# Six of the twelve stack transfers issued by GpSimd instead of SyncE in a vision-transformer tower

## Chip, cores and metric

The kernel runs on all 8 cores of one Trainium2 chip. Each core works on its own 8 of the 64 images and the cores exchange nothing. The time is that of the slowest core, in device microseconds (us).

## What is computed

The reference cuts each 3x224x224 image into 196 patches, projects each to 192 features, adds a class token and a position table (197 tokens), and then runs two attention blocks and an MLP:

```python
h = tok(x)                                  # [64, 197, 192]
h = h + attn(layernorm(h))                  # 12 heads of 16: relu(1 + s + s*s/2) / row sum
n = layernorm(h)
x1 = n + branch_attention(layernorm(n))     # 12 heads of 16: softmax(s)
h = h + x1 + branch_mlp(layernorm(x1))      # 192 -> 768 -> 192, gelu
```

Half of the images use the full branch and half a sum of three channel-masked ones. All arithmetic is float32 or float32 split into a rounded part and a remainder.

## The kernel before

Each core takes its 8 images as 4 pairs (0 to 3). A pair passes through embedding, the first attention ("a"), the second attention ("b") and the MLP. The work is cut into named steps, and one hand-written string of letters (`MERGE`) merges the steps of all pairs into one list. **Every engine walks this same list** and does its own part of each step, so the list fixes the order on each engine's queue: SyncE's (SP) in `sync_step`, GpSimd's (POOL) in `pool_step`, and so on. An engine that waits on a semaphore holds up all that stands behind it in its own queue.

The step in question is `stack`. After the `qk` steps, the queries and keys of a pair lie in four tiles, `qk_hi` and `qk_lo` (rounded part and remainder), by feature in partitions. The stack step copies them, SBUF to SBUF, into `q_st` and `k_st`, each of six column tiles, in which every fourth partition holds hi, hi, lo (queries) or hi, lo, hi (keys) of one feature, so that one matmul makes all three products. One transfer (L709) moves 32 partitions of 1188 float32 to tiles 0 to 2, or to tiles 3 to 5, of one stack, 148.5 KB. There are twelve in a step: `b2 = 0` moves tiles 0 to 2 (three to `q_st`, three to `k_st`) and `b2 = 1` tiles 3 to 5. Each half has a semaphore of its own, `stack_in_x0` and `stack_in_x1`. The step happens eight times: four pairs, attentions a and b.

The readers are TensorE's 12 score steps of an attention (for b there are 12 `max` steps ahead of them, which find each row's maximum, VectorE's `neg_max`, L1084). Steps 0 to 3 read tiles 0 and 1, steps 4 to 7 tiles 2 and 3, steps 8 to 11 tiles 4 and 5, so that the sixth step is the first to need the second half:

```python
g, i, hp = n // 4, (n // 2) % 2, n % 2      # unit(n): tile = 2 * g + hp
stacked = f"stack_in_{x}{unit(n)[3] // 3}"
pe.wait_ge(sem[stacked], ...)
```

In b a further SP step, `mrow` (L723), moves the transposed maxima into `q_st_b` before the scores may start. The rest of SP's queue is the loading of images (L684) and weights (L551), the copies for the MLP (L717) and the stores (L694). POOL's queue holds small steps: `rstd` (L947, a power of the variance, for which VectorE's normalisation `xn`, L1036, waits), the residual sum (L966), `y` (L958, L971) and the sums ahead of the MLP (L976, L979). POOL issues no transfer.

Of the kernel before, what the change touches and what calls it, by code (L numbers as in the profile page):

```python
# [35 lines left out]
def small(p):  # L36
    return SET_OF[p] == "s"
# [394 lines left out]
def build(nc, I, out):  # L432
    f32, f32r = mybir.dt.float32, mybir.dt.float32r
    ALU, ACT, AX = mybir.AluOpType, mybir.ActivationFunctionType, mybir.AxisListType
    plan = Schedule(*order())
    with ExitStack() as ctx:
        def sb(name, shape, dt=f32):
            return ctx.enter_context(nc.sbuf_tensor(name, shape, dt))
# [24 lines left out]
        qk_hi = {x: sb(f"qk_hi_{x}", [128, 3, TP]) for x in "ab"}  # L463
        qk_lo = {x: sb(f"qk_lo_{x}", [128, 3, TP]) for x in "ab"}
        q_st = {x: sb(f"q_st_{x}", [128, 6, TP], f32r) for x in "ab"}
        k_st = {x: sb(f"k_st_{x}", [128, 6, TP], f32r) for x in "ab"}
# [3 lines left out]
        h = [sb(f"h_{s}", [T, 4, D]) for s in range(H_SLOTS)]  # L470
# [28 lines left out]
        sem = {n: ctx.enter_context(nc.semaphore(n)) for n in sorted(plan.end)}  # L499
# [4 lines left out]
        stacks_clear = ctx.enter_context(nc.semaphore("stacks_clear"))  # L504
# [30 lines left out]
        def wait_prepared(eng, task):  # L535

            eng.wait_ge(sem["setup_done"], plan.upto("setup_done", (0, "w", task, 0)))
# [109 lines left out]
        def wait_read(eng, steps):  # L647

            last = {}
            for st in sorted(steps, key=plan.pos.get):  # L650
                last[plan.turn[st]] = st
            for t, st in last.items():
                eng.wait_ge(sem[f"bank_read{t}"], plan.upto(f"bank_read{t}", st))
# [7 lines left out]
        def wait_xn(eng, step, i):  # L661
# [4 lines left out]
            else:  # L666
                eng.wait_ge(sem["xn_ready"], plan.upto("xn_ready", (p, x, "norm", n // 4), i + 1))

        def sync_step(sp, step):
            p, x, what, n = step  # L670
            if x == "l":
                setup_sync(sp, step)
            if what == "img":
                b = 2 * p + n

                if b >= IMG_SLOTS:
                    q, m = divmod(b - IMG_SLOTS, 2)
                    sp.wait_ge(sem["tok_made"], plan.upto("tok_made", (q, "a", "tok", 2 * m + 1)))
                for k in range(IMG_PARTS):
                    part = slice(k * DC // IMG_PARTS, (k + 1) * DC // IMG_PARTS)  # L680
                    if b == 0:

                        sp.dma_start(w_tok[:, part, :], I["w_tok"][:, part, :]).then_inc(first_in[k], 16)
                    sp.dma_start(img[b % IMG_SLOTS][:, part, :], I["x"][b, :, part, :])\  # L684
                        .then_inc(sem[f"img_in{b % IMG_SLOTS}"] if b else first_in[k], 16)
                if b == 0:
                    sp.dma_start(pos[:, :, :], I["pos"]).then_inc(pos_in, 16)
                    sp.dma_start(ident[:, :], I["ident"]).then_inc(ident_in, 16)
            if what == "out":

                for i in range(2):
                    wait_read(sp, [(p, "b", "fback", i)])
                    for u in range(2):
                        sp.dma_start(out[2 * p + i, u * T:u * T + T - u, :], y[p % Y_SLOTS][0:T - u, 2 * i + u, :])\  # L694
                            .then_inc(sem[f"out_done{p % Y_SLOTS}"], 16)
            if what == "stack":

                wait_read(sp, [(p, x, "qk", 2)])
                if p == 0:
                    sp.wait_ge(stacks_clear, 4)  # L700
                else:
                    t = plan.turn[(p - 1, x, "score", 11)]
                    sp.wait_ge(sem[f"bank_full{t}"], plan.upto(f"bank_full{t}", (p - 1, x, "score", 11)))
                for b2 in range(2):
                    for side, dst, kinds in ((0, q_st, "hhl"), (1, k_st, "hlh")):
                        for g, kind in enumerate(kinds):
                            src = (qk_hi if kind == "h" else qk_lo)[x]
                            r = 64 * side + 32 * b2
                            sp.dma_start(dst[x][g:128:4, 3 * b2:3 * b2 + 3, :].bitcast(f32), src[r:r + 32, :, :])\  # L709
                                .then_inc(sem[f"stack_in_{x}{b2}"], 16)  # L710
            if what == "copies":

                sp.wait_ge(sem["hi_ready"], plan.upto("hi_ready", (p, "b", "xT", 5)))
                sp.wait_ge(sem["hi_ready"], plan.upto("hi_ready", (p, "b", "xT", 4)))
                moves = [((0, 1), (64, 1)), ((32, 2), (96, 2)), ((0, 2), (0, 3))] + ([] if small(p) else [((96, 1), (32, 3))])
                for (to, c), (at, k) in moves:
                    sp.dma_start(x_mlp[to:to + 32, c, :].bitcast(f32), x_mlp[at:at + 32, k, :].bitcast(f32))\  # L717
                        .then_inc(sem["copies_in"], 16)
            if what == "mrow":

                wait_read(sp, [step])
                for e in range(2):
                    sp.dma_start(q_st["b"][64 * e + 63:64 * e + 64, :, :].bitcast(f32),  # L723
                                 max_rows[6 * e:6 * e + 6, :]).then_inc(sem["mrow_in"], 16)
# [212 lines left out]
        def pool_step(pool, step):  # L937
            p, x, what, n = step
            if x in "lw":
                return  # L940
            hp, yp = h[p % H_SLOTS], y[p % Y_SLOTS]
            if what == "stats" and n % 2:

                pool.wait_ge(sem["var_ready"], plan.upto("var_ready", step))
                k = (x, n // 2)
                first = 0 if k == ("b", 0) else 1
                nc.gpsimd.tensor_tensor(rstd[k][:, first:2, :], ve[k][:, first:2, :],  # L947
                                        neg_half[:, 4 * first:8].rearrange("p (a b) -> p a b", b=4), ALU.pow).then_inc(sem["rstd_ready"], 1)
            if (x, what, n) == ("b", "norm", 0):

                pool.wait_ge(sem["rstd_ready"], plan.upto("rstd_ready", (p, "b", "stats", 1)))
                if p >= Y_SLOTS:

                    name = f"out_done{p % Y_SLOTS}"
                    pool.wait_ge(sem[name], plan.upto(name, (p - Y_SLOTS, "b", "out", 0)))
                k = ("b", 0)
                for tt in range(4):
                    ins = nc.gpsimd.tensor_scalar(yp[:, tt, :], hp[:, tt, :], mv[k][:, tt, 0:1], rstd[k][:, 0, tt:tt + 1],  # L958
                                                  ALU.subtract, ALU.mult)
                ins.then_inc(sem["y_ready"], 1)  # L960
            if what == "residual":

                pool.wait_ge(sem["xn_ready"], plan.upto("xn_ready", (p, "a", "norm", 0)))
                if p == 0:
                    wait_prepared(pool, "const")
                nc.gpsimd.tensor_tensor(hp[:, :, :], hp[:, :, :], const_out["a"][:, :].unsqueeze(1).to_broadcast([T, 4, D]),  # L966
                                        ALU.add).then_inc(sem["hb_ready"], 1)
            if what == "const":

                pool.wait_ge(sem["y_ready"], plan.upto("y_ready", (p, "b", "norm", 0)))  # L970
                nc.gpsimd.tensor_tensor(yp[:, :, :], yp[:, :, :], const_out[SET_OF[p]][:, :].unsqueeze(1).to_broadcast([T, 4, D]),  # L971
                                        ALU.add).then_inc(sem["yb_ready"], 1)
            if what == "sum":

                pool.wait_ge(sem["xn_ready"], plan.upto("xn_ready", (p, "b", "norm", 1)))
                nc.gpsimd.tensor_tensor(yp[:, :, :], yp[:, :, :], hp[:, :, :], ALU.add).then_inc(sem["f_half"], 1)  # L976

                pool.wait_ge(sem["f_half"], plan.upto("f_half", step))
                nc.gpsimd.tensor_tensor(yp[:, :, :], yp[:, :, :], const_fc2[SET_OF[p]][:, :].unsqueeze(1).to_broadcast([T, 4, D]),  # L979
                                        ALU.add).then_inc(sem["f_ready"], 1)  # L980
# [138 lines left out]
        with nc.Block() as block:  # L1119
            @block.sync  # L1120
            def _(sp):
                for step in plan.steps:
                    sync_step(sp, step)

                for k in range(Y_SLOTS):
                    sp.wait_ge(sem[f"out_done{k}"], plan.end[f"out_done{k}"])
# [114 lines left out]
```

## Time and profile before

| | us |
|---|---|
| median of 3 runs | 347.68 (347.31 to 348.37) |
| profiled execution, its own time | 346.32 |
| its slowest core's span (core 3) | 344.5 |
| spans of the 8 cores | 340.9 to 344.5 |
| TensorE busy | 291.5 (85%) |
| VectorE busy | 211.0 (61%) |
| ScalarE busy | 166.5 (48%) |
| GpSimd busy | 73.5 (21%) |

The profile is one execution, seen on its slowest core. The 346.32 us are the span and some 1.8 us around it. Issuing a transfer is not counted as busy time of an engine, so SP's work shows only in the timeline of its queue.

### The profile page before, as it was taken

Reading aid. Unit: us, or ns where it says so; the run is one execution under the profiler, and the core shown is the slowest. Engines: PE = TensorE matmul, PEld = TensorE weight load, DVE = VectorE, ACT = ScalarE, POOL = GpSimd, SP = SyncE. Lnnn points to the kernel's source line nnn. Section 1 sums busy time; section 2 is a strip of 40 time slices with the busy share of each in tenths; the row PEclk is TensorE's granted clock in tenths of the full one; section 3 lists DMA queues with packets and bytes.
Section 4 is the critical chain, followed back from the end, with each engine's and each line's share of the span. In section 5 each row is a group of like instructions: output and inputs, shape, how many; then the busy total and the mean of one; then the engine's idle time right before and its main releaser. Section 6 shows DMA issues by size and latency. Waiting matters only on the chain.

```text
span 344.5 us, 7023 instructions; the slowest of 8 cores (340.9 to 344.5 us)
## 1 busy us (share of the span) xinstructions
PE 291.5 (85%) x2716; PEld 215.9 (63%) x2716; DVE 211.0 (61%) x502; ACT 166.5 (48%) x272; POOL 73.5 (21%) x54
## 2 busy tenths in 40 slices
PE   1969879989779799979999897998878766999695
PEld 1859748866567578747786365664646644577373
DVE  4482595576975368986578968299632893025502
ACT  1011563466038962376986575640775206743540
POOL 8030200282004505030004428000090005001300
PEclk9986989999799999976999899899978955569998
DMA  7771844707308156020270010710102500100101
GB/s 178 238 214 44 226 160 91 213 4 183 102 8 217 65 121 186 2 71 2 47 186 2 18 37 0 160 54 2 40 2 58 158 0 2 25 0 2 28 15 53
DMA packets 12365, 27.69 MB, mean 80 GB/s; under 512 B 3227, under 2 KB 6190, under 8 KB 12334
## 3 DMA queue, kind: packets, MB, share of 16 engines
q1 hardware_dynamic: 12334, 27.25, 29.8%
q8 instruction: 22, 0.36, 0.4%
q14 instruction: 9, 0.07, 0.1%
HBM read 10.63 MB, written 1.21 MB: 34 GB/s over the span
## 4 chain that ended last, share of the span: by engine, by line
PE 48%; issue 15%; DVE 15%; DMA 7%; ACT 7%; SPq 4%; POOL 3%; ACTq 0%; DVEq 0%; POOLq 0%
PE psum L616 36%; PE psum L779 6%; DVE neg_max L1084 5%; PE psum L754 3%; PE psum L815 2%; DMA img<-in_x 2%; ACT probs L904 2%; DMA q_st_b<-qk_lo_b 2%; ACT x_mlp L873 2%; DVE xn L1036 2%; POOL y L958 2%; DVE xT L1047 1%; DMA k_st_b<-qk_hi_b 1%; SPq L551 1%; ACT whole L866 1%
## 5 line engine op out<-in xcount | busy, mean ns | idle before, releaser
L904 ACT ACTIVATE probs<-psum 99x792 f32<-99x792 f32 x96 | 74.8, 832 | 29.0 <-PE psum L616 28.9
L947 POOL TENSOR_TENSOR rstd_b<-ve_b,neg_half 99x8 f32<-99x8 f32 (+1 forms) x8 | 10.7, 1336 | 191.6 <-DVE ve_b L1028 191.6
L1084 DVE TENSOR_REDUCE neg_max<-psum 99x4 f32<-99x788 f32 x48 | 43.8, 970 | 1.0 <-PE psum L616 0.9
L616 PE MATMUL psum<-w_tok,img 128*99 128x192 f32 x192 | 35.1, 340 | 7.5 <-DMA img<-in_x 7.5
L930 ACT ACTIVATE hid<-psum,bias_fc 128x396 f32<-128x396 f32 x48 | 27.3, 594 | 22.1 <-PE psum L779 21.8
L616 PEld LDWEIGHTS psum<-w_tok,img 128*99 128x99 f32 x192 | 31.9, 174 | 8.9 <-DMA img<-in_x 8.1
L779 PE MATMUL psum<-x_mlp,w_fc 128*128 128x396 f32 x132 | 32.5, 374 | 1.4 <-DMA x_mlp<-x_mlp 1.2
L616 PE MATMUL psum<-hid,w_fc 128*32 128x396 f32 x288 | 28.1, 535 | 1.7 <-DVE hid L1067 1.7
L616 PE MATMUL psum<-probs,vt_b 99*32 99x198 f32 (+1 forms) x384 | 27.7, 420 | 1.8 <-ACT probs L904 1.7
L876 ACT ACTIVATE xT<-psum 128x396 fp32r<-128x396 f32 (+1 forms) x24 | 11.0, 493 | 37.4 <-PE psum L754 37.3
L754 PE MATMUL psum<-ident,xn 99*128 99x99 f32 (+1 forms) x160 | 22.3, 274 | 6.3 <-DVE xn L1036 4.6
L779 PEld LDWEIGHTS psum<-x_mlp,w_fc 128*128 128x128 f32 x132 | 23.6, 197 | 5.6 <-issue 3.7
L616 PE MATMUL psum<-k_st_b,q_st_b 63*99 63x198 f32 x192 | 19.2, 303 | 8.0 <-DVE neg_max L1084 6.7
L616 PE MATMUL psum<-q_st_b,k_st_b 64*99 64x198 f32 x192 | 19.3, 323 | 7.6 <-DMA q_st_b<-qk_lo_b 6.9
L616 PEld LDWEIGHTS psum<-q_st_b,k_st_b 64*99 64x99 f32 x192 | 13.7, 201 | 17.9 <-issue 16.1
L616 PE MATMUL psum<-probs,vt_a 99*32 99x198 f32 (+1 forms) x384 | 21.9, 349 | 2.4 <-DVE xT L1047 1.8
L754 PEld LDWEIGHTS psum<-ident,xn 99*128 99x128 f32 (+1 forms) x160 | 16.2, 136 | 11.5 <-issue 8.7
L616 PEld LDWEIGHTS psum<-k_st_b,q_st_b 63*99 63x99 f32 x192 | 12.6, 179 | 15.8 <-DVE neg_max L1084 10.6
L616 PE MATMUL psum<-q_st_a,k_st_a 64*99 64x198 f32 x192 | 17.8, 287 | 3.3 <-DVE qk_lo_b L1077 1.7
L1047 DVE TENSOR_TENSOR xT<-psum,xT 128x396 fp32r<-128x396 f32 (+1 forms) x24 | 13.6, 566 | 10.3 <-ACT xT L876 10.0
L958 POOL TENSOR_SCALAR y<-h,mv_b,rstd_b 99x192 f32<-99x192 f32 x16 | 19.3, 1218 | 2.5 <-DMA out<-y 2.1
L616 PEld LDWEIGHTS psum<-q_st_a,k_st_a 64*99 64x99 f32 x192 | 11.5, 166 | 12.3 <-issue 5.5
(112 smaller groups left out, 470.7 us busy)
## 6 DMA issues: line engine op xcount, KB each, us to landing
img<-in_x SPq DMA_DIRECT2D x16, 297.0 KB, 4.1
q_st_a<-qk_hi_a SPq DMA_DIRECT2D x16, 148.5 KB, 2.9
k_st_a<-qk_hi_a SPq DMA_DIRECT2D x16, 148.5 KB, 3.1
q_st_b<-qk_hi_b SPq DMA_DIRECT2D x16, 148.5 KB, 2.8
k_st_b<-qk_hi_b SPq DMA_DIRECT2D x16, 148.5 KB, 3.0
hid<-in_w_fc SPq DMA_DIRECT2D x3, 768.0 KB, 6.3
q_st_a<-qk_lo_a SPq DMA_DIRECT2D x8, 148.5 KB, 3.2
k_st_a<-qk_lo_a SPq DMA_DIRECT2D x8, 148.5 KB, 3.0
```

The lines of the kernel that those rows point to most:

```text
L616: return nc.tensor.matmul(dst, lhs, rhs, start=first, stop=last)
L754: ins = nc.tensor.transpose(psum[0:high - low, place(t), tt * T:(tt + 1) * T], xn[s][:, tt, low:high], ident[0:T, 0:T])
L779: ins = nc.tensor.matmul(psum[:, place(t), 0:TP], w_fc1[0:rows, k, m * 128:(m + 1) * 128], x_mlp[0:rows, c, :], start=j == 0 and (level == ...
L815: ins = nc.tensor.transpose(psum[0:T, place(t), g * 128:(g + 1) * 128], oT[x][:, g, n * T:(n + 1) * T], ident[:, :])
L873: ins = nc.scalar.activation(dst, src, ACT.Identity, bias=affine[rows, k, 1, n % 2:n % 2 + 1], scale=affine[rows, k, 0, n % 2:n % 2 + 1])
L876: ins = nc.scalar.activation(dst, src, ACT.Identity)
L904: nc.scalar.activation(probs[:, 2 * (w % 2) + n % 2, :, :], psum[0:T, 2 * t:2 * t + 2, 0:TP], func, bias=bias)\
L930: nc.scalar.activation(hid[:, hid_slot(p, m, level), :], psum[:, place(t), 0:TP], ACT.Gelu, bias=bias_fc1[:, m:m + 1]).then_inc(sem[f"bank ...
L947: nc.gpsimd.tensor_tensor(rstd[k][:, first:2, :], ve[k][:, first:2, :], neg_half[:, 4 * first:8].rearrange("p (a b) -> p a b", b=4), ALU.p ...
L958: ins = nc.gpsimd.tensor_scalar(yp[:, tt, :], hp[:, tt, :], mv[k][:, tt, 0:1], rstd[k][:, 0, tt:tt + 1], ALU.subtract, ALU.mult)
L1047: nc.vector.tensor_tensor(low, full, xT[xs][0:rows, c, :].bitcast(f32), ALU.subtract)\
L1084: nc.vector.tensor_reduce(dst, src, AX.X, ALU.max, negate=True).then_inc(sem[f"bank_read{t}"], 1)
```

## The change

The body of the stack step becomes a function `fill_stack`, which does one half. SP calls it for `b2 = 0`, POOL for `b2 = 1`, each with the waits that SP alone had before. In POOL's queue the call stands where the stack step stands in the list.

```diff
+        def fill_stack(eng, queue, step, b2):
+            p, x, _, _ = step
+            wait_read(eng, [(p, x, "qk", 2)])
+            if p == 0:
+                eng.wait_ge(stacks_clear, 4)
+            else:
+                t = plan.turn[(p - 1, x, "score", 11)]
+                eng.wait_ge(sem[f"bank_full{t}"], plan.upto(f"bank_full{t}", (p - 1, x, "score", 11)))
+            for side, dst, kinds in ((0, q_st, "hhl"), (1, k_st, "hlh")):
+                for g, kind in enumerate(kinds):
+                    src = (qk_hi if kind == "h" else qk_lo)[x]
+                    r = 64 * side + 32 * b2
+                    queue.dma_start(dst[x][g:128:4, 3 * b2:3 * b2 + 3, :].bitcast(f32), src[r:r + 32, :, :])\
+                        .then_inc(sem[f"stack_in_{x}{b2}"], 16)
...
             if what == "stack":
-                wait_read(sp, [(p, x, "qk", 2)])
...
-                for b2 in range(2):
...
+                fill_stack(sp, nc.sync, step, 0)
...
@@ pool_step
+            if what == "stack":
+                fill_stack(pool, nc.gpsimd, step, 1)
```

POOL's queue from the first `rstd` of pair 0 to the `h` of pair 1, before (line numbers of the kernel before; the names in brackets are the semaphores waited for):

```order
L947 ISA
L947 TENSOR_TENSOR rstd_a<-ve_a,neg_half 99x4 [waits var_ready,constants_made]
L966 TENSOR_TENSOR h<-h,const_out_a 99x768 [waits setup_done,xn_ready]
L947 TENSOR_TENSOR rstd_a<-ve_a,neg_half 99x4 [waits var_ready]
L966 TENSOR_TENSOR h<-h,const_out_a 99x768 [waits xn_ready]
```

The same piece of POOL's queue now (line numbers of the changed kernel, five higher from there on):

```order
L952 TENSOR_TENSOR rstd_a<-ve_a,neg_half 99x4 [waits var_ready,constants_made]
L971 TENSOR_TENSOR h<-h,const_out_a 99x768 [waits setup_done,xn_ready]
L682 DMA q_st_a<-qk_hi_a 32x1188 [waits stacks_clear,bank_read4]
L682 DMA q_st_a<-qk_hi_a 32x1188
L682 DMA q_st_a<-qk_lo_a 32x1188
L682 DMA k_st_a<-qk_hi_a 32x1188
L682 DMA k_st_a<-qk_lo_a 32x1188
L682 DMA k_st_a<-qk_hi_a 32x1188
L952 TENSOR_TENSOR rstd_a<-ve_a,neg_half 99x4 [waits var_ready]
L971 TENSOR_TENSOR h<-h,const_out_a 99x768 [waits xn_ready]
```

Six transfers and their wait now stand ahead of pair 1's `rstd`.

SP's queue around the first stack of attention b (pair 0), before:

```order
L709 DMA q_st_b<-qk_hi_b 32x1188 [waits stacks_clear,bank_read2]
...
L709 DMA q_st_b<-qk_hi_b 32x1188 x2
L709 DMA q_st_b<-qk_lo_b 32x1188
L709 DMA k_st_b<-qk_hi_b 32x1188
L709 DMA k_st_b<-qk_lo_b 32x1188
L709 DMA k_st_b<-qk_hi_b 32x1188
L684 DMA img<-in_x 128x594 [waits tok_made]
L684 DMA img<-in_x 128x594
L723 DMA q_st_b<-qk_lo_b 1x6x396 [waits bank_read3]
```

And now:

```order
L682 DMA q_st_b<-qk_hi_b 32x1188 [waits stacks_clear,bank_read2]
L682 DMA q_st_b<-qk_hi_b 32x1188
L682 DMA q_st_b<-qk_lo_b 32x1188
L682 DMA k_st_b<-qk_hi_b 32x1188
L682 DMA k_st_b<-qk_lo_b 32x1188
L682 DMA k_st_b<-qk_hi_b 32x1188
L700 DMA img<-in_x 128x594 [waits tok_made]
L700 DMA img<-in_x 128x594
L726 DMA q_st_b<-qk_lo_b 1x6x396 [waits bank_read3]
```

The image load, which stood behind twelve transfers, stands behind six.

## Rows read from the trace of the kernel before

**Rows 1.** The page: span and busy time of each engine.

```profile
span 344.5 us, 7023 instructions; the slowest of 8 cores (340.9 to 344.5 us)
PE 291.5 (85%) x2716; PEld 215.9 (63%) x2716; DVE 211.0 (61%) x502; ACT 166.5 (48%) x272; POOL 73.5 (21%) x54
```

**Rows 2.** Timeline of SP's queue (start, length): stacks a and b of pair 0, b of pairs 1 and 3.

```profile
32.63 1.15 SPq L709 DMA_DIRECT2D q_st_a<-qk_hi_a  x2
...
77.95 1.10 SPq L709 DMA_DIRECT2D q_st_b<-qk_hi_b  x2
...
80.96 0.58 SPq L709 DMA_DIRECT2D k_st_b<-qk_hi_b  x1
...
85.55 1.38 SPq L684 DMA_DIRECT2D img<-in_x  x2
...
122.85 1.10 SPq L709 DMA_DIRECT2D q_st_b<-qk_hi_b  x2
...
263.39 1.15 SPq L709 DMA_DIRECT2D q_st_b<-qk_hi_b  x2
...
266.44 0.58 SPq L709 DMA_DIRECT2D k_st_b<-qk_hi_b  x1
```

**Rows 3.** The view of tile k_st_b, all its transfers: from issue to landing.

```profile
DMA to landing us min/median/max: 2.8/3.0/4.9
```

**Rows 4.** Windows: length, busy time of PE, PEld, DVE, ACT, POOL; then PEclk, DMA share, GB/s.

```profile
42.00:44.00 2.00, 2.00 (x31) 1.46 (x28) 1.93 (x3) 2.00 (x4) 1.79 (x1) 1.00 0.83 274
...
82.00:84.00 2.00, 1.99 (x28) 1.49 (x21) 1.24 (x3) 0.56 (x2) 0.00 (x0) 1.00 0.92 224
84.00:86.00 2.00, 1.56 (x18) 1.41 (x16) 1.08 (x4) 0.71 (x2) 0.00 (x0) 1.00 0.86 228
```

**Rows 5.** The chain that ended last, from 80 to 90 us (start, length, what).

```profile
80.96 4.86 DMA k_st_b<-qk_hi_b
...
86.42 3.63 DVE neg_max L1084 x4
```

**Rows 6.** What PE waited for, in total: us, times, longest.

```profile
PE psum L616 <- DMA q_st_b<-qk_lo_b: 6.9, 4, 3.5
...
PE psum L616 <- DMA k_st_b<-qk_hi_b: 0.4, 1, 0.4
```

**Rows 7.** Timeline of PE: first uses of a half (the end shows what it waited for).

```profile
85.95 0.79 PE L616 MATMUL psum<-k_st_b,q_st_b 63*99 63x198 f32 x12 [0.44 <-DMA k_st_b<-qk_hi_b]
...
89.22 0.43 PE L616 MATMUL psum<-k_st_b,q_st_b 63*99 63x198 f32 x4 [0.46 <-DVE neg_max L1084]
...
116.23 0.61 PE L616 MATMUL psum<-q_st_a,k_st_a 64*99 64x198 f32 x8
...
270.40 0.43 PE L616 MATMUL psum<-k_st_b,q_st_b 63*99 63x198 f32 x4
...
274.26 0.43 PE L616 MATMUL psum<-k_st_b,q_st_b 63*99 63x198 f32 x4 [0.92 <-DVE neg_max L1084]
```

**Rows 8.** Timeline of POOL: two memsets, three `rstd`, and the `h` of pair 2.

```profile
1.10 0.10 POOL L1131 MEMSET neg_half<- 99x8 f32 x1
1.14 2.07 POOL L1133 MEMSET k_st_b<- 128x2376 f32 x1
...
39.57 1.02 POOL L947 TENSOR_TENSOR rstd_a<-ve_a,neg_half 99x4 f32<-99x4 f32 x1 [13.99 <-DVE ve_a L1028]
...
75.39 1.03 POOL L947 TENSOR_TENSOR rstd_a<-ve_a,neg_half 99x4 f32<-99x4 f32 x1
79.83 1.83 POOL L966 TENSOR_TENSOR h<-h,const_out_a 99x768 f32<-99x768 f32 x1 [3.41 <-DVE xn L1036]
...
130.94 1.03 POOL L947 TENSOR_TENSOR rstd_b<-ve_b,neg_half 99x4 f32<-99x4 f32 x1 [14.04 <-DVE ve_b L1028]
```

**Rows 9.** The chain that ended last, behind pair 1's `rstd` at 39.57.

```profile
40.63 1.25 DVE xn L1036 x4
42.11 1.83 DVE hid L577
```

More of the change, by code:

```diff
@@ L696, in sync_step @@
             if what == "stack":
-                wait_read(sp, [(p, x, "qk", 2)])
[L699 to L703, printed above, removed]
-                for b2 in range(2):
[L705 to L710, printed above, removed]
+                fill_stack(sp, nc.sync, step, 0)
             if what == "copies":
```

## Prediction

> **What bounds the kernel now.** I read the page first, then the chain that ended last, then what TensorE waited for, and last the queues around the eight stack steps. On the page TensorE is busy for 291.5 of 344.5 us, 85% [rows 1]. No single queue bounds the kernel: TensorE carries the chain for most of the way and hands it to another engine where a pair changes its stage. The stack steps are such places.
>
> What a stack step costs today is seen in SP's queue. In pair 0's attention b the twelve transfers follow each other at 0.6 us (80.96 less 77.95, over five), and SP is busy for 7.6 us, from 77.95 to 85.55, until the image load behind them goes out [rows 2]. A transfer lands a median of 3.0 us after its issue [rows 3]. So the first half (tiles 0 to 2, six transfers) is there 3.0 + 3.0 = 6.0 us after the step begins, and the second half (tiles 3 to 5) after 7.0 + 3.0 = 10 us.
>
> Who waits for that? In pair 0's b the chain runs through the first half: its sixth transfer lands 4.86 us after its issue, and VectorE then goes from maximum to maximum from 86.42 on [rows 5]. TensorE itself idled only 0.44 us for that landing, and this is all that it waits for either half in the whole execution; its other wait for the b stacks, 6.9 us, is for the small `mrow` transfers [rows 6, 7]. When tile 3 is first needed in the b of pairs 0 and 3, at 89.22 and at 274.26, TensorE is waiting for VectorE's maxima and not for a transfer [rows 7]. **The first half is on the path, the second half hardly.** The change quickens the second.
>
> Nor are the transfers only a matter of issuing. While a stack is moved, the 16 DMA engines are busy for 0.86 to 0.92 of the time at 224 to 228 GB/s; the most that I find in such a stretch, with loads beside it, is 274 GB/s [rows 4]. There is little room for a second stream beside the first.
>
> **The change, part by part.** The sum is made against the profiled execution, 346.32 us, a span of 344.5 and 1.8 around it. It lies 1.36 us under the median of the runs, 347.68; I add the sum to the median.
>
> *Removed from SP:* six issues, 6 x 0.6 = 3.7 us in each of eight steps. What stands behind them goes out that much earlier: image and weight loads mostly. I cost the gain at nothing, because TensorE's waits for the stacks and `mrow` hold no more than is told above, and an `mrow` comes long after its stack, with a free queue ahead of it. The loss I count below: the image loads of pair 0's b move from 85.55 to about 81.9 and meet the tail of the first half [rows 2].
>
> *Added to POOL:* six issues with two waits. The trace has no transfer issued by POOL, so the cost of one, c, must be bounded. Below: POOL's shortest operation, 0.10 us; above: a memset of a whole stack, 2.07 us; between them SP's own 0.6 and the 1.02 us that POOL takes for a power of four columns, a short job done by its own program [rows 2, 8]. I take c = 1.02, the nearest in kind: POOL is held for 6 x 1.02 = 6.1 us per step. This can hurt in three places. In pair 0's a, pair 1's `rstd` stands right behind the six: they start at 32.63 like SP's and end at 38.8, and `rstd` starts at 39.57 today, because its variance comes then [rows 2, 8]. Nothing is lost, with 0.8 us to spare. In pair 0's b, pair 2's `h` starts at 84.1 instead of 79.83; it is read behind that pair's scores, which begin at 116.23 [rows 7, 8]. In pair 1's b, the six end at 122.85 + 6.1 = 129.0, and the `rstd` behind them starts at 130.94 [rows 2, 8]. Nothing in either.
>
> *Moved, the second half:* it lands 5 x 1.02 + 3.0 = 8.1 us after the start, by the landing time of SP's transfers, where it was 10 us. Two microseconds earlier are worth nothing where VectorE sets the pace [rows 7].
>
> *Slowed, the first half:* this is the term that decides. In the 3.0 us in which SP puts out its first half, POOL puts out nearly three transfers on the same DMA engines. Three are 3 x 152 kB = 456 kB, 1.7 us of moving at 274 GB/s and 2.0 at 224 [rows 4]. At worst the first half waits for all of it, 2.0 us; at best they fit into the gaps, 0. I take 0.8: the gaps (0.08 to 0.14 of the time) hold only a little, but POOL's third comes so late that most of it moves behind SP's sixth. Where does it count?
> - Pair 0, b: VectorE's maxima start on the landing. One late transfer (4.86 us against a median of 3.0) sets it today, and part of the delay may vanish behind that one, but the image loads are added. I take 0.8 of 0 to 2.0.
> - Pair 3, b: SP's sixth issue at 266.44 and 3.0 give 269.4, and TensorE starts at 270.40, so that the first 1.0 us is free on this core [rows 2, 7]; the other cores differ by some tenths. I take 0.4 of 0 to 1.0.
> - The other six: the halves are wanted where TensorE has other work ahead of them or VectorE is late; 0, with 0.5 as the upper end for all.
>
> **Sum:** 0.8 + 0.4 = 1.2 us more, between 0 and 3.5. 346.32 becomes 347.5 for the profiled execution, and 347.68 becomes **348.9 us** for the median, 0.35% slower, with a range of its own from 348.2 to 350.6.
>
> **The rivals.**
>
> *A. POOL's issue is dear, and POOL's own work comes late.* The mechanism is c, the place pair 1's `rstd`. The point from which it decides is where the six end after the variance is there: 32.63 + 6c = 39.57, so c = 1.15 [rows 2, 8]. Above it `rstd` starts late, and `rstd`, `xn` and VectorE's work on the weights stand one behind the other on the chain [rows 9]: every 0.1 us of c costs 0.6 us there. At c = 1.5 that is 2.1 us and with my sum 351.0. At c = 2.07 `rstd` starts at 45.05 instead of 39.57 (5.5 us); tile 3 of pair 0's b lands at 77.95 + 10.35 + 3.0 = 91.3, where it is wanted at 89.22 (2.1); that of pair 3's b at 263.39 + 13.35 = 276.7, where it is wanted at 274.26 (2.5) [rows 2, 7]. With the 1.2 this makes 11.3 us, 359.0. For it speaks that POOL's arithmetic costs 1.02 us and up and that c = 1.15 is only a little above the row that I chose; against it, that a simple memset of POOL takes 0.10. Chance 0.28, most of it below 353.5.
>
> *B. Nothing to be measured.* SP's six go out first, and POOL's first packets come a c later. At 274 GB/s or better the first half loses 0 to 0.4 us, and the sum is under 0.6 us: 347.3 to 348.3, at 347.8. For it speaks that 152 kB in 0.6 us is 250 GB/s, hardly more than what is moved: the issue, too, sets the rate. Chance 0.26.
>
> *C. Faster by over 1 us.* If issuing were the bottleneck, the halves would land together and all that stands behind would come earlier. The rows limit the profit: 0.44 us that TensorE waits for a half in pair 0's b, and as much again in pair 3's b and pair 0's a on cores whose work starts on the landing: 3 x 0.44 = 1.3, 346.4. Chance 0.10. The Trainium skill (Perfetto Trace Analysis, DMA Optimizations) speaks for this side: balancing transfers over the engines that can issue them may help where generating them, and not the transfer, is what is slow. The Trainium skill (DMA: Bandwidth & Descriptors, Issuing engines are not separate DMA queues) speaks against it: transfers of all issuers run on the same 16 DMA engines and interleave, and only issue time is saved. By the first rule the time would be near 346.4, by the second 347.7 or above; a busy share of 0.86 to 0.92 is on the side of the second [rows 4].
>
> *D. The change does not do what it says,* because POOL reaches the step late. Nearest to that is pair 0's b, where POOL is free at 76.42 and SP starts at 77.95 [rows 2, 8]; I leave 0.03 for it, on the slow side.
>
> **How the numbers follow.** Forecast 0.33, A 0.28, B 0.26, C 0.10, D 0.03. A measurement of this kernel tells a change from none at about 0.3%, or 1.04 us: 346.64 to 348.72. *Faster* by more is C, 0.10. *Same* is B and the low part of the forecast (0.13 of its 0.33, as its range starts at 348.2): 0.39. *Slower* is the rest, 0.51. The range goes from 346.9, which leaves out most of C, to 353.5, which leaves out the upper third of A: nearly 0.2 outside.
>
> **What would show it right or wrong.** In the profile of the changed kernel POOL's timeline shows six transfers per step, and their spacing is c; below 1.15, A is dead. The first half's sixth landing, now 3.0 us after its issue in the median, should be later by 0.5 to 1 us, and VectorE's first maximum in pair 0's b (86.42) with it. The DMA engines should be near 1 busy in the first 4 us of a step, at 230 to 275 GB/s. I am wrong if the first half lands as before (then B), if `rstd` waits for POOL's queue (then A), or if TensorE's idle time ahead of the maxima shrinks and the second half's earlier landing shows in the time (then C).

## The result, and the profile after

The changed kernel takes 379.81 us (median of four runs, 377.41 to 382.94) where the kernel before took 348.02 (347.31 to 349.57): a ratio of 1.0928, 95% interval 1.0856 to 1.0999. It is slower, as forecast, but by 9.3% instead of 0.35%, far outside the range. The profiled execution, 377.41 us, has a span of 375.6 on core 0. That core lies 9 us above core 3 at a lower clock, so I read the steps on core 3, which is also the core of the rows of before. In this execution cores 4 to 7 (one die) are by their median 1.2% longer, at a lower clock, than cores 0 to 3, as happens in some executions of any kernel; only cores 0 to 3 of it are read below.

The page (span, busy time, then the DMA queues with packets, MB and share of 16 engines), and behind it the view of the cores:

```profile
span 375.6 us, 7031 instructions; the slowest of 8 cores (365.2 to 375.6 us)
PE 303.4 (81%) x2716; PEld 225.5 (60%) x2716; DVE 212.5 (57%) x502; ACT 167.3 (45%) x272; POOL 97.7 (26%) x102
...
q1 hardware_dynamic: 10030, 19.95, 21.5%
q0 software_dynamic: 2304, 7.30, 8.6%
```

```profile
core 0: 375.6 us, clock 0.853
...
core 3: 366.7 us, clock 0.888
```

The change does what it says: POOL has 48 instructions more, and 2304 packets have a queue of their own. (POOL's issues, unlike SP's, are counted as busy: its busy time on core 0 grew by 25.5 us, 48 times 0.53.) VectorE and ScalarE are as busy as before to 1% [rows 1]. So this is waiting, and the place is the one that the forecast named. SP's queue in pair 0's b, core 3 (start, length), answers to [rows 2]:

```profile
85.22 1.09 SPq L682 DMA_DIRECT2D q_st_b<-qk_hi_b  x2
86.36 0.58 SPq L682 DMA_DIRECT2D q_st_b<-qk_lo_b  x1
86.98 1.75 SPq L682 DMA_DIRECT2D k_st_b<-qk_hi_b  x1
88.77 2.12 SPq L682 DMA_DIRECT2D k_st_b<-qk_lo_b  x1
90.94 2.71 SPq L682 DMA_DIRECT2D k_st_b<-qk_hi_b  x1
93.69 1.35 SPq L700 DMA_DIRECT2D img<-in_x  x2
```

POOL's queue in the same stretch, the same core:

```profile
85.49 1.16 POOL L682 DMA_DIRECT2D q_st_b<-qk_hi_b  x2 [2.28 <-DVE qk_lo_b L1082]
86.64 0.53 POOL L682 DMA_DIRECT2D q_st_b<-qk_lo_b  x1
...
88.22 0.53 POOL L682 DMA_DIRECT2D k_st_b<-qk_hi_b  x1
88.76 1.84 POOL L971 TENSOR_TENSOR h<-h,const_out_a 99x768 f32<-99x768 f32 x1
```

POOL starts 0.27 us behind SP and puts all six out by 88.75, at 0.53 us each. SP gets three out at its usual 0.6; then its own issues take 1.75, 2.12 and 2.71 us. What should have taken 3.7 us holds it from 85.22 to 93.65. The windows of core 3 (columns as in [rows 4]) show what moves meanwhile:

```profile
86.00:88.00 2.00, 1.88 (x36) 1.27 (x36) 1.81 (x6) 2.00 (x4) 2.00 (x5) 1.00 0.83 140
88.00:90.00 2.00, 1.99 (x37) 1.08 (x26) 0.38 (x1) 1.51 (x3) 1.98 (x3) 1.00 0.91 193
90.00:92.00 2.00, 2.00 (x20) 1.85 (x21) 1.24 (x5) 0.49 (x1) 0.60 (x1) 1.00 0.93 202
92.00:94.00 2.00, 0.76 (x9) 0.59 (x7) 0.71 (x3) 0.49 (x1) 0.00 (x0) 1.00 0.91 222
94.00:96.00 2.00, 0.00 (x0) 0.00 (x0) 0.00 (x0) 0.00 (x0) 0.00 (x0) 1.00 0.87 220
```

With two queues the DMA engines are no busier than with one, and move no more: 193 to 222 GB/s, against 224 and 228 [rows 4]. From 94 to 96 us every compute engine of the core stands still while a stack is on its way. The chain that ended last, the use in TensorE's timeline, and TensorE's waits (us, times, longest), all of core 3, answer to [rows 5, 7, 6]:

```profile
88.77 2.12 SPq L682
...
90.94 5.71 DMA k_st_b<-qk_hi_b
...
97.25 3.64 DVE neg_max L1089 x4
```

```profile
96.78 0.80 PE L616 MATMUL psum<-k_st_b,q_st_b 63*99 63x198 f32 x12 [4.02 <-DMA k_st_b<-qk_hi_b]
```

```profile
PE psum L616 <- DMA k_st_b<-qk_hi_b: 12.7, 4, 4.4
PE psum L616 <- DMA k_st_a<-qk_hi_a: 9.5, 3, 4.9
...
PE psum L616 <- DMA q_st_b<-qk_lo_b: 6.9, 4, 3.5
```

22.2 us of waiting for first halves, in seven of the eight steps, where it was 0.4 in one. The wait for `mrow` is the same 6.9. Step by step on core 3, in us after the step's first issue (the last landing of the first half, from the landing records, and TensorE's first use of it; "room" is use less landing):

| step | before: lands | used | room | after: lands | used | use later by |
|---|---|---|---|---|---|---|
| pair 0, a | 6.4 | 6.5 | 0.1 | 11.2 | 11.3 | 4.8 |
| pair 1, a | 7.2 | 10.0 | 2.8 | 11.1 | 11.2 | 1.2 |
| pair 0, b | 7.9 | 8.0 | 0.1 | 11.4 | 11.5 | 3.5 |
| pair 2, a | 6.3 | 14.1 | 7.8 | 11.2 | 14.1 | 0 |
| pair 1, b | 6.7 | 9.2 | 2.5 | 10.8 | 10.9 | 1.7 |
| pair 3, a | 6.6 | 7.5 | 0.9 | 10.9 | 11.0 | 3.5 |
| pair 2, b | 7.0 | 8.8 | 1.8 | 11.5 | 11.7 | 2.9 |
| pair 3, b | 6.3 | 7.0 | 0.7 | 11.3 | 11.4 | 4.4 |

The last column sums to 22.0, and core 3's span grew by 366.7 - 344.5 = 22.2. The two agree, though not term by term: TensorE's idle time on core 3 grew by 18.7 us (53.0 to 71.7), less than its new waits of 21.8, and its busy time by 3.5 (291.5 to 295.0). The second half lands 8.9 to 10.8 us after the start, in all eight steps 0.7 to 1.8 before the first, and nobody had asked for it.

Core 0 went from 341.9 to 375.6, 33.7 more; the same sum there gives 24.9. The other 9 us go with the granted clock: TensorE took 303.4 us for the matmuls that took it 290.9, and core 0's mean clock fell from 0.907 to 0.853. Two windows of core 0 after, around pair 2's b, and the place of the second in the kernel before (core 0):

```profile
246.00:252.00 6.00, 3.06 (x20) 1.88 (x18) 3.32 (x6) 1.93 (x4) 0.00 (x0) 0.94 0.22 63
252.00:258.00 6.00, 6.00 (x54) 3.40 (x54) 4.53 (x7) 0.59 (x1) 0.00 (x0) 0.50 0.00 0
```

```profile
224.70:230.70 6.00, 5.02 (x64) 3.25 (x64) 6.00 (x9) 1.13 (x2) 0.00 (x0) 1.00 0.00 0
```

TensorE stood idle for half of the six microseconds with the wait, and in the six behind it the granted clock was 0.50 (1.2 GHz), where before it was 1.00 (2.4 GHz). But the wait alone does not do it. Core 3 waited nearly as long at this place (2.7 us for the half, core 0 2.9), and its clock stayed at 1.00:

```profile
238.70:244.70 6.00, 3.29 (x26) 2.12 (x26) 3.67 (x6) 2.25 (x5) 0.00 (x0) 1.00 0.24 63
244.70:250.70 6.00, 5.13 (x66) 3.35 (x66) 6.00 (x10) 1.19 (x2) 0.00 (x0) 1.00 0.01 3
```

On cores 0 to 3 TensorE's busy time grew by 12.5, 2.0, 4.0 and 3.5 us. A lower mean clock comes with the change in other executions too (0.859 to 0.865 on seven of the eight cores in the one of 378.98 us, where the profile of before has 0.891 to 0.907). That the waits bring it is argued, not shown: no run holds the clock fixed.

### The profile page after: what moved, and what is told of

It is laid out like the page before. It is cut to its first block, busy times and chain, and to the rows that moved or that the text cites. A ratio compares the mean times of both kernels' runs of the same rounds, so it can differ in the third digit from the quotient of the medians.

```text
span 375.6 us, 7031 instructions; the slowest of 8 cores (365.2 to 375.6 us)
## 1 busy us (share of the span) xinstructions
PE 303.4 (81%) x2716; PEld 225.5 (60%) x2716; DVE 212.5 (57%) x502; ACT 167.3 (45%) x272; POOL 97.7 (26%) x102
## 3 DMA queue, kind: packets, MB, share of 16 engines
q0 software_dynamic: 2304, 7.30, 8.6%
## 4 chain that ended last, share of the span: by engine, by line
PE 39%; issue 14%; SPq 13%; DMA 12%; DVE 12%; ACT 8%; POOL 2%; ACTq 0%; DVEq 0%; POOLq 0%
PE psum L616 31%; SPq L682 10%; PE psum L782 4%; DVE neg_max L1089 4%; DMA k_st_a<-qk_hi_a 4%; DMA k_st_b<-qk_hi_b 4%; ACT probs L907 2%; PE psum L757 2%; DMA img<-in_x 2%; DMA q_st_b<-qk_lo_b 2%; DVE hid L1072 2%; ACT x_mlp L876 1%; PE psum L818 1%; ACT whole L869 1%; DVE xn L1041 1%
## 5 line engine op out<-in xcount | busy, mean ns | idle before, releaser
L616 PE MATMUL psum<-w_tok,img 128*99 128x192 f32 x192 | 37.3, 355 | 8.0 <-DMA img<-in_x 7.9
L952 POOL TENSOR_TENSOR rstd_b<-ve_b,neg_half 99x8 f32<-99x8 f32 (+1 forms) x8 | 10.8, 1345 | 121.9 <-DVE ve_b L1033 121.9
L616 PEld LDWEIGHTS psum<-w_tok,img 128*99 128x99 f32 x192 | 33.6, 182 | 9.7 <-DMA img<-in_x 8.6
L616 PE MATMUL psum<-k_st_b,q_st_b 63*99 63x198 f32 x192 | 22.9, 363 | 17.8 <-DMA k_st_b<-qk_hi_b 13.8
L616 PEld LDWEIGHTS psum<-k_st_b,q_st_b 63*99 63x99 f32 x192 | 16.1, 231 | 26.8 <-issue 19.9
L616 PE MATMUL psum<-q_st_a,k_st_a 64*99 64x198 f32 x192 | 19.2, 309 | 13.9 <-DMA k_st_a<-qk_hi_a 10.7
L879 ACT ACTIVATE xT<-psum 128x396 fp32r<-128x396 f32 (+1 forms) x24 | 11.1, 493 | 40.4 <-PE psum L757 40.3
L616 PE MATMUL psum<-hid,w_fc 128*32 128x396 f32 x288 | 27.1, 518 | 1.7 <-DVE hid L1072 1.7
L616 PEld LDWEIGHTS psum<-q_st_a,k_st_a 64*99 64x99 f32 x192 | 12.9, 186 | 23.7 <-issue 17.8
L616 PE MATMUL psum<-probs,vt_a 99*32 99x198 f32 (+1 forms) x384 | 25.6, 394 | 0.4 <-ACT probs L907 0.2
L682 POOL DMA_DIRECT2D q_st_a<-qk_hi_a x8 | 4.6, 572 | 65.6 <-DVE qk_lo_a L1082 65.6
```

The source lines that it names most:

```text
L616: return nc.tensor.matmul(dst, lhs, rhs, start=first, stop=last)
L682: queue.dma_start(dst[x][g:128:4, 3 * b2:3 * b2 + 3, :].bitcast(f32), src[r:r + 32, :, :])\
L879: ins = nc.scalar.activation(dst, src, ACT.Identity)
```

## The experiments

**Theory S** (sharing): the DMA engines serve both queues alike. As POOL's issue is cheap, its six transfers are queued within some 3.5 us, beside SP's, and the first half is complete when nearly the whole stack is, not when half of it is. Each experiment has a rival that it is to tell apart. All edits are to the changed kernel, but for that of experiment 8. Ratios are to the kernel before on the same chip (345.7 to 346.4 us), with 95% intervals.

**1. The halves change queues** (`swap`).

```diff
-                fill_stack(sp, nc.sync, step, 0)
+                fill_stack(sp, nc.sync, step, 1)
...
-                fill_stack(pool, nc.gpsimd, step, 1)
+                fill_stack(pool, nc.gpsimd, step, 0)
```

> GpSimd issues tiles 0 to 2 and SyncE tiles 3 to 5; otherwise the changed kernel. Theory S (shared engines: two queues do not move more bytes per us than one, so both halves land near the end of all twelve): the first half, now GpSimd's, lands about 10 us after the step's start instead of 11.4, TensorE still waits for it in seven of eight steps, and the time is 370 to 378 us. Rival R (only SyncE's queue is starved, GpSimd's goes ahead of it): the first half lands 6 to 7 us after the start and the time is 346 to 352.

369.72 us, ratio 1.0673 (1.0604 to 1.0741), a little under S's range. On core 3 the first half, now POOL's, lands 10.0 to 10.6 us after the start and SP's 11.0 to 12.5. Whichever queue has the first half, it is late, so the delay is not a handicap of SP's queue. POOL's half is the quicker by about 1 us both ways. So TensorE's first uses on core 3 come 6.7 us sooner in sum than in the change (86.6 us against 93.3), the larger part of the 10.1 us by which this is faster than the change.

**2. POOL issues all twelve, in the order of before** (`all_pool`).

```diff
-                fill_stack(sp, nc.sync, step, 0)
+                pass
...
+                fill_stack(pool, nc.gpsimd, step, 0)
                 fill_stack(pool, nc.gpsimd, step, 1)
```

> GpSimd issues all twelve, tiles 0 to 2 first; SyncE none. Theory S: one queue again, served in order, so the first half lands 6 to 7 us after the start, the second about 10, and the time returns to 346 to 353 us (GpSimd is held 6.4 us per step, which its other work bears). Rival W (a transfer issued by GpSimd is slow in itself, 4.5 to 6.5 us to landing): the first half lands after 9 us or more and the time is above 365.

351.46 us, 1.0146 (1.0088 to 1.0203). The first half lands at 6.6 to 6.9 us in six steps, and at 9.2 and 9.1 in the a of pairs 0 and 2, where SP, with no stack ahead of it, sends image and weight loads beside the stack. TensorE's waits for a half (the slowest core, 7):

```profile
PE psum L616 <- DMA k_st_a<-qk_hi_a: 3.0, 1, 3.0
PE psum L616 <- DMA k_st_b<-qk_hi_b: 2.3, 2, 1.6
```

One queue is nearly as good as the other; two at once are the trouble. The 5.3 us of these waits are about the 1.5% that remain. The longest is in the a of pair 0, where the loads beside the stack cost 2.8 us (core 3). Another is for the second half of pair 3's b, where POOL's queue pauses between two issues (core 3); what holds it there is not known:

```profile
273.90 0.53 POOL L682 DMA_DIRECT2D k_st_b<-qk_hi_b  x1 [2.31 <-issue]
```

**3. POOL's half waits until the first half has landed** (`pool_waits`).

```diff
             if what == "stack":
+                pool.wait_ge(sem[f"stack_in_{x}0"], plan.upto(f"stack_in_{x}0", step))
                 fill_stack(pool, nc.gpsimd, step, 1)
```

> The changed kernel, but GpSimd issues its six only when the first half has landed. Theory S: the first half lands 6 to 7 us after the start as in the kernel before; the second half then at about 12 us, 2 later than before, and pair 1's rstd behind it some 2 us late: 350 to 357 us. Rival W or a slow SyncE whenever GpSimd also issues: first half at 9 us or more, above 365.

358.85 us, 1.0389 (1.0318 to 1.046), 2 us above S's range. The first half is back at 6.0 to 7.5 us. Now the second is late: it lands at 12.8 to 15.9. In pair 0's b TensorE waits for it (core 3):

```profile
98.83 1.32 PE L616 MATMUL psum<-k_st_b,q_st_b 63*99 63x198 f32 x12 [4.21 <-DMA k_st_b<-qk_hi_b]
```

The place of the prediction's rival A shows here too, because the six themselves wait: pair 1's `rstd` starts only when they are out (the slowest core, 6), where it started at 39.57 [rows 8]:

```profile
42.20 0.53 POOL L682 DMA_DIRECT2D k_st_a<-qk_hi_a  x1
42.75 1.04 POOL L953 TENSOR_TENSOR rstd_a<-ve_a,neg_half 99x4 f32<-99x4 f32 x1
```

So it is the overlap that made the first half late, and before the change the second half was in time with little to spare: on core 3 it landed 0.2, 1.0 and 0.9 us before its first use in pair 0's a, pair 0's b and pair 3's b.

**4. SP issues all twelve as before; POOL issues six tiny transfers per step** (`pool_tiny`), 32 rows of 16 bytes to scrap memory.

```diff
                 fill_stack(sp, nc.sync, step, 0)
+                fill_stack(sp, nc.sync, step, 1)
...
-                fill_stack(pool, nc.gpsimd, step, 1)
+                pool.wait_ge(ident_in, 16)
+                for k in range(6):
+                    at = 4 * (6 * (2 * p + "ab".index(x)) + k)
+                    nc.gpsimd.dma_start(scrap[k % 3:128:4, at:at + 4], ident[0:32, 0:4]).then_inc(scrap_in, 16)
```

> SyncE issues all twelve as in the kernel before, and GpSimd issues six transfers of 32 x 16 bytes from a constant tile into a scrap tile nobody reads, at the place where the change puts its six. Theory S: almost no bytes, so the landings stay at 6.3 and 10.4 us and the time at 347 to 350 us. Rival I (it is GpSimd's issuing that slows SyncE's issuing): SyncE's issues take 2 us each as in the changed kernel and the time is above 360.

346.98 us, 1.0031 (1.0007 to 1.0056). Landings and uses are as before (the sum of uses on core 3 is 72.0 us, before 71.1). Issuing on POOL costs next to nothing; the bytes do it.

**5. POOL moves tile 3 alone** (`pool_third`): six transfers, a third of the bytes. Tiles 4 and 5 are not filled, so that the last four scores of a step are made from whatever those tiles hold.

```diff
+                    c = 1 if b2 else 3
-                    queue.dma_start(dst[x][g:128:4, 3 * b2:3 * b2 + 3, :].bitcast(f32), src[r:r + 32, :, :])\
+                    queue.dma_start(dst[x][g:128:4, 3 * b2:3 * b2 + c, :].bitcast(f32), src[r:r + 32, 0:c, :])\
```

> GpSimd's six transfers move only tile 3 of each half, a third of the bytes; tiles 4 and 5 are left out (the scores of steps 9 to 12 are computed from what the tiles hold). Theory S: the first half shares with a third of the bytes, so it lands 2 to 2.5 us after 6.3 instead of 5, at 8 to 9 us, and the time goes up by a third to a half of the change's loss: 354 to 364 us. Rival N (the number of transfers or queues counts, not the bytes): first half at 11 us, above 370.

352.41 us, 1.0186 (1.0155 to 1.0217): under S's range, and far from a cost that goes by the number of transfers. The DMA issues on core 3 (KB each, median us from issue to landing):

```profile
k_st_b<-qk_hi_b SPq DMA_DIRECT2D x8, 148.5 KB, 4.0
...
k_st_b<-qk_hi_b POOLq DMA_DIRECT2D x8, 49.5 KB, 3.5
```

4.0 us lies between 3.0 [rows 3] and the change's 5.6. S has the right sign and is not linear: a third of the bytes costs a fifth of the time, as the first microseconds of delay fall into the room of the table.

**6. ScalarE issues the second half** (`on_act`), in the place of GpSimd.

```diff
+            if what == "stack":
+                fill_stack(act, nc.scalar, step, 1)
...
-            if what == "stack":
-                fill_stack(pool, nc.gpsimd, step, 1)
```

> The second half is issued by ScalarE, whose queue like SyncE's has its descriptors made by hardware, instead of GpSimd. Theory S: the same bytes on the same 16 engines from two queues, so the first half lands late again, but with both queues issuing at 0.6 us the shares are even and both halves land 9 to 11 us after the start; 362 to 380 us, ScalarE's own delays of 3.7 us per step among it. Rival P (it is GpSimd's kind of queue that is served ahead of SyncE's): the first half lands at 6.5 to 8 us.

403.5 us, 1.1644 (1.16 to 1.1689), above every expectation. On core 3 the first half lands at 11.2 to 11.9 us in six steps, as with POOL; the queue's kind is not the cause. In the b of pairs 1 and 2 ScalarE starts 3.4 and 1.5 us behind SP, and the first half lands at 7.9 and 9.0: the less overlap, the sooner. The extra time is ScalarE's: its issues are held like SP's, in step with them, and its own work stands behind them for 7 us. SP and ScalarE in pair 0's b, and TensorE's wait for ScalarE's `probs`, which was 4.2 us before (all core 3):

```profile
92.87 1.94 SPq L682 DMA_DIRECT2D k_st_b<-qk_hi_b  x1
94.85 1.69 SPq L682 DMA_DIRECT2D k_st_b<-qk_lo_b  x1
...
92.87 1.96 ACTq L682 DMA_DIRECT2D k_st_b<-qk_hi_b  x1
94.86 1.70 ACTq L682 DMA_DIRECT2D k_st_b<-qk_lo_b  x1
...
97.69 2.27 ACT L909 ACTIVATE probs<-psum 99x792 f32<-99x792 f32 x3 [7.23 <-issue]
```

```profile
PE psum L616 <- ACT probs L909: 13.0, 12, 7.4
```

**7. POOL sends its keys first** (`pool_keys_first`). The q transfers read partitions 0 to 63, the k transfers 64 to 127. In the change both queues send q, q, q, k, k, k, so they read the same side at once.

```diff
-            for side, dst, kinds in ((0, q_st, "hhl"), (1, k_st, "hlh")):
+            both = ((0, q_st, "hhl"), (1, k_st, "hlh"))
+            for side, dst, kinds in both[::-1] if b2 else both:
```

> The changed kernel, but GpSimd issues the three key transfers before the three query transfers. Theory S with equal engines: no change, the first half lands at 11.4 us, 375 to 382. Rival C (the bytes are held up because both queues read queries, partitions 0 to 63, at the same time, and then both keys): reading from different partitions at a time, all twelve are moved sooner, the first half lands at 8 to 10 us and the time is 358 to 372 us.

360.23 us, 1.0408 (1.0372 to 1.0445): the loss falls from 9.3% to 4.1% by the order alone. The first half lands at 9.0 to 9.9 us on core 3, the second at 8.3 to 9.5. The windows around pair 0's b (start 83.07):

```profile
86.00:88.00 2.00, 1.98 (x35) 1.09 (x26) 0.54 (x2) 1.36 (x3) 1.98 (x3) 1.00 0.99 264
88.00:90.00 2.00, 2.00 (x21) 1.86 (x20) 1.24 (x6) 0.49 (x1) 0.45 (x1) 1.00 1.04 279
90.00:92.00 2.00, 0.61 (x7) 0.44 (x5) 0.55 (x3) 0.49 (x1) 0.00 (x0) 1.00 0.79 259
```

The engines now move 259 to 279 GB/s. The Trainium skill (SBUF — State Buffer, Door 1: The DMA port swizzle) states that partitions 32 apart share a DMA port of the memory and partitions 64 apart do not. By that rule the q transfers of both halves are read through the same 8 of 16 ports, and the rates of this run agree with it. What is left, 4%, I put down to the sharing; no run separates it.

**8. The kernel before, with SP alternating q and k** (`sp_alternate`).

```diff
                 for b2 in range(2):
-                    for side, dst, kinds in ((0, q_st, "hhl"), (1, k_st, "hlh")):
-                        for g, kind in enumerate(kinds):
+                    for g in range(3):
+                        for side, dst, kinds in ((0, q_st, "hhl"), (1, k_st, "hlh")):
+                            kind = kinds[g]
```

> The kernel before, SyncE alone, but each half is issued query, key, query, key instead of three queries and three keys. Theory S: issuing at 0.62 us sets the landing, nothing changes: 347 to 349 us. Rival C: transfers that follow each other read different partitions, each moves faster, and the first half lands 0.3 to 0.6 us earlier: 345.5 to 347 us.

346.56 us, 1.001 (0.9983 to 1.0038): no difference. The first half lands mostly earlier (5.8 to 6.9 us on core 3, before 6.3 to 7.9), but the uses stay (sum 71.6 against 71.1): below that, other work sets the start. So a first half that lands 0.4 us sooner in the mean gives nothing that can be measured.

**9 and 10. Both queues alternate sides**, POOL opposite to SP (`opposite`, shown) or in step with it (`in_step`, where both take `both` as it stands).

```diff
-            for side, dst, kinds in ((0, q_st, "hhl"), (1, k_st, "hlh")):
-                for g, kind in enumerate(kinds):
+            both = ((0, q_st, "hhl"), (1, k_st, "hlh"))
+            for g in range(3):
+                for side, dst, kinds in both[::-1] if b2 else both:
+                    kind = kinds[g]
```

> Both queues alternate sides; SyncE goes query, key, query, key and GpSimd key, query, key, query, so that at any time one reads partitions 0 to 63 and the other 64 to 127. Theory C (two queues that read the same half of the partitions at once are slowed): as with the keys first, 356 to 363 us, first half landing 9 to 10 us after the start of a step (11 to 12 in the changed kernel). Rival M (what hurts is only that a queue sends three transfers of one half in a row): the same 356 to 363 us. So this run alone tells C and M from a third, L (GpSimd's half gets its share whatever the order, and the gain of the keys first came by chance of these three-in-a-row orders): 375 to 383 us, landing at 11 to 12.

> As opposite, but GpSimd also goes query, key, query, key, in step with SyncE: both queues read the same half at the same time, and each queue changes halves with every transfer. Theory C: the collision stays, 372 to 382 us, first half landing 10.8 to 12 us after the start; where the queues fall out of step, down to 366. Rival M: alternating within each queue is enough, 356 to 363 us, landing at 9 to 10, the same as opposite.

`opposite` takes 365.11 us, 1.0571 (1.0486 to 1.0657), above C's and M's range and below L's; `in_step` 372.05, 1.0753 (1.0618 to 1.0889), at the foot of C's. The two are not clearly apart: their intervals overlap, and the executions take 364.06 to 368.73 us in the one and 368.74 to 374.63 in the other. The first half lands at 9.1 to 10.5 us in the one and at 9.3 to 10.3 in the other (9.7 and 9.9 in the mean), nearly the same, as M has it and C does not. But the queues do not keep step, so neither run set up the condition that was to be compared. From the records of the single rows on core 3, each put down to its transfer by its rank in the queue, I counted when both queues were on one side: a third of the time or a little more in `opposite`, 0.25 to 0.29 in `in_step`, and on different sides 0.29 to 0.31 and 0.31 to 0.37, by the way of counting. In the change it is 0.59 on one side and 0.04 on different ones, with the keys first 0.02 and 0.66, and the landings go with it roughly: 11.2 us in the change, 9.4 with the keys first, these two runs between.

L is out, then. M falls by experiment 7, where each queue also sends three of one side in a row, as in the change, and which is the quickest of the four. That the order matters is shown; that the time which both queues spend on one side is what counts fits the two extremes, and these two runs only roughly. Whether it counts because of the half of the partitions that is read or because of the tile that is written (q transfers all write `q_st`, k transfers `k_st`) stays open.

No version beat the kernel before.

## Why the prediction was wrong

**The cost of an issue on POOL.** Taken as 1.02 us, from an arithmetic instruction; it is 0.53, inside the bounds (0.10 to 2.07) and near SP's own 0.6, which was the other row at hand. This killed rival A: POOL was free in time, and pair 1's `rstd` still waited for its variance (core 0):

```profile
38.64 1.04 POOL L952 TENSOR_TENSOR rstd_a<-ve_a,neg_half 99x4 f32<-99x4 f32 x1 [3.19 <-DVE ve_a L1033]
```

But a cheap issue was the bad case, not the good one: it brings the rival stream sooner.

**"Nearly three transfers" beside the first half.** This is the step that failed. In the first 3.5 us all six of POOL's were queued, and "most of it moves behind SP's sixth" was wrong: in pair 0's b POOL's sixth, issued at 88.22, landed at 95.95, ahead of SP's at 96.65. The prediction also kept SP's pace at 0.6 us. Held in its own issues, SP sent its sixth 5.7 us after the start and not 3.0, which is 2.7 of the 3.5 us by which the landing there is later. By the prediction's own rates six are 912 kB, 3.3 us at 274 GB/s and 4.1 at 224. The measured delay of the first half is 3.5 to 5.0 us on core 3, 4.4 in the mean of the table, against 0.8 taken and 2.0 as the upper end. So the price per byte was nearly right and the count was wrong. The order has a part in it: both queues read q and then k, at 193 to 222 GB/s; with POOL's keys first, at 259 to 279, the same six delay the first half by 2.6 us in the mean (experiment 7). The forecast of 230 to 275 had no reason behind it why two queues should do better than 224.

**"The other six: 0, with 0.5 as the upper end."** They cost 14.1 of the 22.0 us. The argument was that TensorE had waited only 0.44 us for a half. A wait tells how late a transfer was, not how early: the room in the table was 0.1 us in the a of pair 0, 0.7 and 0.9 in the two of pair 3, under 3 everywhere but in pair 2's a. The delay of each step less its room gives 4.7, 1.1, 3.4, 0, 1.6, 3.4, 2.7 and 4.3, together 21.2 of the 22.0. All those rooms could be read from the trace before.

**Pairs 0 and 3, b.** The mechanism and the place were right: VectorE's maxima start on the landing, 97.25. The terms were 0.8 and 0.4; they measured 3.5 and 4.4. The 1.0 us of free time in pair 3 was about right (0.7).

**What was freed on SP.** Costed at nothing, and there was nothing to free: SP's six issues took 8.4 us in pair 0's b, more than all twelve before (7.6). The image load behind them went out 8.5 us after the start, not at 4.

**The second half.** Forecast at 8.1 us after the start; it came at 8.9 to 10.8 and, as said, nobody needed it.

**The rivals B, C and D.** B and D are out: the first half landed late in all eight steps, and POOL began each step less than 0.3 us behind SP (core 3). As to C, the Trainium skill (DMA: Bandwidth & Descriptors, Issuing engines are not separate DMA queues) says that the transfers of all issuers interleave on the same 16 engines. The runs agree: the first half came 4.4 us later in the mean, and the rate did not rise. The other rule, that of the Trainium skill (Perfetto Trace Analysis, DMA Optimizations), says that balancing may help where generating the transfers is what is slow. In such a kernel the time would have been the prediction's rival C, 346.4. The runs show that this one is not such a case: six more issues on POOL without their bytes change 0.3% (experiment 4), the bytes moved to a second queue 9%.

**The clock.** No term stood for it. On core 0 it is 9 to 12.5 of the 33.7 us (what the table's sum leaves, and the growth of TensorE's busy time), on core 3 at most 3.5. By the difference of medians (31.8) against core 3's 22.2 it is, as an estimate, nearer to core 0's in the time of the kernel.

## What to carry to other kernels

A second queue does not only bring its own transfers sooner: its transfers share the DMA engines with those that are wanted first, from its first packet on. Before splitting a load, ask in which order the bytes are wanted, and whether the engines are already busy (here 0.86 to 0.92); if they are, keep one queue in order of need. Price a delay at every place of use by the room between landing and use, not by the wait seen today; and give a row that is twice as cheap as you chose its own case, because cheap issuing can be the harmful side.

## What the runs showed of the hardware

- GpSimd issued a transfer of 32 rows of 4752 bytes in 0.53 us, less than SyncE's 0.58, and went on at that pace with six in a row, and with twelve but for a pause of 2.3 us in two of the eight steps (core 3).
- SyncE's own issue was held while another queue was moving stacks: in pair 0's b its last three took 1.75 to 2.71 us instead of 0.58 in the change, 0.81 to 1.05 with a third of the bytes beside them, and up to 1.94 with ScalarE, whose issue was held equally, up to 1.96. GpSimd's stayed at 0.53 in the change.
- With GpSimd and SyncE side by side, GpSimd's half landed first, by 0.7 to 2.3 us, whichever half it was.
- In pair 0's b two queues that both sent q, q, q, k, k, k moved 193 to 222 GB/s; with one of them sending its keys first they moved 259 to 279.
- A wait of TensorE did not by itself lower its granted clock: at the same place, core 0 fell to 0.50 behind a wait of 2.9 us and core 3 stayed at 1.00 behind one of 2.7.
